# Another order of the last steps of each attention pass, on three engines

## The edit

TensorE turns the feed-forward input ahead of slot NT, which holds the last `pv_` and the second last `wo_`; before, it did so behind that slot. ScalarE copies the output of the second last P times V (`ot_(T - 1, 2)`) ahead of the second weight piece and of P's four copies, and scales the feed-forward input ahead of the last output copy. VectorE splits the first half of the feed-forward input ahead of slot NT and the second half behind it.

```diff
@@ tensor_program, pass_A
                 iteration(NIT - 1)
+                ffn_first()
                 slot(NT, 0)
-                ffn_first()
                 slot(NT + 1, 1)
@@ scalar_program, pass_A
                 sc_(T, 3, 0)
                 sc_(T, 3, 1)
+                ot_(T - 1, 2)
                 w1_piece(1)
                 pt_(T, 3, 0)
                 pt_(T, 3, 1)
                 pt_(T, 3, 2)
                 pt_(T, 3, 3)
-                ot_(T - 1, 2)
                 w1_piece(2)
                 w1_piece(3)
-                slot(NT, 0)
+                return lambda: slot(NT, 0)
@@ scalar_program, ffn
                 if not joined:
                     tr(0, 0)
                 if l0:
+                    last_output()
                     prep_w2(pas)
                     next_loads()
                 rest()
@@ vector_program, pass_A
                 w1_piece(3)
-                slot(NT, 0)
                 e.wait_ge(s_plAD[0], NT * (run + 1) + OFF)
                 e.wait_ge(s_plAD[1], NT * (run + 1) + OFF)
-                ffn_first()
+                ffn_first(0)
+                slot(NT, 0)
+                ffn_first(1)
                 slot(NT + 1, 1)
@@ vector_program, ffn
-                def tr(n, par):
+                def tr(n, par, halves=range(KD)):
                     G = G0 + n
-                    for k in range(KD):
+                    for k in halves:
...
                 if l0:
-                    return norm, first, rest, finish
+                    return norm, lambda k: tr(0, 0, (k,)), rest, finish
```

More of the change, by code:

```diff
@@ L1423, in loads_F, with ffn @@
                 prep['B'] += 2 + 2 * CF
-            def ffn(pas, cb, l0, final=False, next_loads=None, more=False, follow=None):
+            def ffn(pas, cb, l0, final=False, next_loads=None, more=False, follow=None, last_output=None):
                 ternary, joined = l0 and pas == NRUN - 1, pas == NRUN
@@ L1726, in scalar_program @@
                     loads_B(l)
-                    pass_A(run)
-                    ffn(run, CH * GRP * run, True, next_loads=following, more=more, follow=linear_begin if run == DEPTH - 1 else None)
+                    last_output = pass_A(run)
+                    ffn(run, CH * GRP * run, True, next_loads=following, more=more, follow=linear_begin if run == DEPTH - 1 else None, last_output=last_output)
                 if c == 0:
```

## What the kernel has to compute

```python
def _layer(x, wqkv, qs, ksc, wo, lg, lb, w1, b1, w2, b2):
    h = shift_token(x)
    q, k, v = jnp.split(h @ wqkv, 3, axis=-1)
    ...                                   # heads, l2norm, rotary
    o = local_attention(q, k, v)          # softmax over 256 keys, window 128
    x = x + o @ wo
    h = shift_token(x)
    h = (h - mu) / jnp.sqrt(var + 1e-05) * lg + lb
    a, g = jnp.split(h @ w1 + b1, 2, axis=-1)
    return x + (a * gelu(g)) @ w2 + b2

x = x + 0.5 * _L0_ffn_ref(_layernorm(x), ...)     # two layers
x = x + _L0_attn_ref(_layernorm(x), ...)
x = x + 0.5 * _L0_ffn_ref(_layernorm(x), ...)     # two layers
x = x + 0.5 * _L1_ffn_ref(_layernorm(x), ...)
x = x + _L1_attn_ref(_layernorm(x), ...)
x = x + 0.5 * _L1_ffn_ref(_layernorm(x), ...)
```

## The kernel as it stood

| what | value |
|---|---|
| time, median of 3 runs | 3074.22 us (3072.13 to 3074.41) |
| profiled execution, its own time | 3073.63 us |
| its span | 3071.7 us |
| TensorE busy | 2927.1 us, 95% |
| VectorE busy | 2340.4 us, 76% |
| ScalarE busy | 1745.9 us, 57% |
| GpSimd busy | 1655.8 us, 54% |
| chain that ended last | TensorE 82%, VectorE 7%, issue 4%, GpSimd 3% |

### Profiler output for the unedited kernel

One profiled execution on the slowest core, in us unless ns is written; L12 is line 12 of the kernel. 1 busy time (PEld: TensorE's weight loads), 2 busy tenths in 40 slices (PEclk: granted clock), 3 DMA queues, 4 the chain that ended last, 5 costly groups with the idle time before them and its releaser, 6 DMA issues.

```text
span 3071.7 us, 95309 instructions
## 1 busy us (share of the span) xinstructions
PE 2927.1 (95%) x34258; PEld 2561.2 (83%) x34258; DVE 2340.4 (76%) x6543; ACT 1745.9 (57%) x4596; POOL 1655.8 (54%) x1836
## 2 busy tenths in 40 slices
PE   6999989989999999998999989989999899999899
PEld 5888878878887888887888878878888788888788
DVE  6888777677777787877677777767777788777766
ACT  4777742267777224775777762257777422554345
POOL 7778830078886224334788851057888345227610
PEclk9999999999999999999999999999999999999999
DMA  4211121021111101000211121012111200100001
GB/s 141 71 45 45 45 82 31 24 62 43 42 39 39 44 20 43 12 11 26 64 42 39 39 87 32 24 32 69 41 40 44 62 21 7 28 1 1 1 15 41
DMA packets 178759, 122.62 MB, mean 40 GB/s; under 512 B 27532, under 2 KB 175336, under 8 KB 178024
## 3 DMA queue, kind: packets, MB, share of 16 engines
q1 hardware_dynamic: 177432, 117.77, 14.3%
q10 hardware_dynamic: 1104, 1.90, 0.2%
HBM read 48.29 MB, written 20.98 MB: 23 GB/s over the span
## 4 chain that ended last, share of the span: by engine, by line
PE 82%; DVE 7%; issue 4%; POOL 3%; DMA 1%; ACT 1%; SPq 1%; DVEq 0%; POOLq 0%; ACTq 0%
PE bank L377 7%; PE bank L379 7%; PE bank L378 7%; PE pair_bank L561 6%; PE scores L522 5%; PE scores L377 4%; PE scores L378 4%; PE scores L379 4%; PE bank L492 3%; PE pair_bank L377 2%; PE pair_bank L788 2%; PE pair_bank L787 2%; PE pair_bank L786 2%; PE scores L732 2%; PE scores L731 2%
## 5 line engine op out<-in xcount | busy, mean ns | idle before, releaser
L2736 POOL TENSOR_TENSOR prob<-prob,rsum 128x384 f32<-128x384 f32 x512 | 457.4, 922 | 254.6 <-DVE rsum L1925 254.6
L1261 ACT ACTIVATE prob<-prob,nmax 128x192 f32<-128x192 f32 x1024 | 452.1, 444 | 158.5 <-DVE nmax L1919 158.5
L1463 ACT ACTIVATE gate<-scores,bias 128x512 f32<-128x512 f32 x192 | 132.4, 690 | 511.9 <-PE scores L379 511.9
L2723 POOL TENSOR_TENSOR rn<-ss,mhalf 128x16 f32<-128x16 f32 x128 | 375.3, 2932 | 10.7
L2704 POOL TENSOR_TENSOR rstd<-meanvar,eps 128x4 f32<-128x4 f32 x48 | 11.0, 230 | 624.1 <-DVE meanvar L1850 624.1
L377 PE MATMUL bank<-wqkv_hi,hT_hi 128*128 128x512 f32 x768 | 335.1, 436 | 8.0 <-DVE hT_lo L1858 3.7
L2730 POOL TENSOR_TENSOR qk<-rot_t 128x512 f32<-128x512 f32 x256 | 322.6, 1280 | 19.4 <-DVE ss L1892 12.7
L1919 DVE CUSTOM_DVE_ANT_0 prob<-scores,masks,rn 128x192 f32<-128x192 f32 x768 | 267.5, 414 | 65.6 <-PE scores L522 65.2
L379 PE MATMUL bank<-wqkv_hi,hT_lo 128*128 128x512 f32 x768 | 305.2, 397 | 0.2 <-issue 0.2
L378 PE MATMUL bank<-wqkv_lo,hT_hi 128*128 128x512 f32 x768 | 303.1, 395 | 0.0
L1268 ACT ACTIVATE probT<-scores 128x384 f32<-128x384 f32 x512 | 225.3, 497 | 10.7 <-PE scores L540 10.7
(11 more groups left out here) (347 smaller groups left out, 9530.9 us busy)
## 6 DMA issues: line engine op xcount, KB each, us to landing
Vlo<-V SPq DMA_DIRECT2D x256, 64.0 KB, 2.0
Vhi<-V SPq DMA_DIRECT2D x256, 64.0 KB, 2.0
H<-Y SPq DMA_DIRECT2D x128, 64.0 KB, 1.8
H<-ya SPq DMA_DIRECT2D x128, 64.0 KB, 1.8
yb<-Y SPq DMA_DIRECT2D x128, 64.0 KB, 1.6
HB<-Y SPq DMA_DIRECT2D x32, 256.0 KB, 2.8
HB<-yb SPq DMA_DIRECT2D x32, 256.0 KB, 3.1
raw<-in_L_ffn_wqkv SPq DMA_DIRECT2D x4, 1536.0 KB
```

The lines of the kernel that those rows point to most:

```text
L1261: e.activation(pb, pb, ACT.Exp, bias=nm[r][:, x:x + 1], scale=-1.0, accum_out=sums[r][:, x:x + 1]).then_inc(s_acEX[gi], 1)
L2723: e.tensor_tensor(rn[u][:, :], ss[u % 2][:, :], mhalf[:, :], ALU.pow).then_inc(s_plRN, 1)
L2736: e.tensor_tensor(pair, pair, rs[:, 2 * gi:2 * gi + 2].unsqueeze(2).to_broadcast([P, 2, KW]), ALU.mult).then_inc(s_plPN[gi], 1)
```

## Timing with the edit

The kernel needs nearly the same time, 0.34% less.

The changed kernel takes 3062.78 us (median of 8 runs, 3059.8 to 3065.76); the kernel before, timed beside it, 3073.25 us. The ratio is 0.9966, with a 95% interval of 0.9955 to 0.9977: faster by 10.5 us. A second comparison on another chip gave 3060.65 against 3076.18 us, ratio 0.9951 (0.9937 to 0.9965).

What follows compares the result with a forecast made beforehand. TensorE, busy 95% of the span, was taken as the bound, with only its idle to win: 3 x 1.1 us plus 0.4 us in the first pass made 3.7 us, so 3070.5 us, range 3064 to 3077.

Steps and rivals of the forecast that it cites:

- its sum: Over the four pass ends: 1.1 us for each of three passes plus 0.4 us in the first, 3.7 us in all.
- What bounds it: Whole kernel: TensorE, busy 95% of the span, so a change of order wins only its idle, 15.6 us at pass ends.
- P times V starts about 0.7 us earlier: Last P times V of a pass: early copy removes the 2.43 us idle, turns put at 1.7 us fill the stretch.
- Nothing is won by taking the turns from behind the second last projection: Behind that projection: copy, difference and add still follow one another, so TensorE's idle grows from 1.05 to about 2.0 us.
- The 0.42 us ahead of the first weight product goes: Feed-forward's start: this idle vanishes, as VectorE's first half split is done beforehand and the second fits beside the last projection.
- Only 0.4 us in the first pass: First pass end: the projection before ends late and delays early copy, weight piece and P's copies; 0.4 us expected.
- the way to 3080 us: Feed-forward's start: the new 2.0 us idle lets the clock fall, 2 to 3 us more per pass, about 10 us.
- the way to 3064 us: Pass ends: the opposite case, a shorter stretch at half clock, would give about 3064 us.
- The hold-up itself: First pass end: the late projection before holds up ScalarE's early copy, and with it the weight piece and P's copies.

Runs made afterwards that it cites:

- the changed kernel's second profile: The changed kernel, nothing altered, profiled again when run beside the one with the copy put back; the profiled execution took 3065.74 us.
- spare turns: Kernel before, with the eight turns of the feed-forward input done one extra time, unread, ahead of the last P times V: 3069.35 us against 3071.99, ratio 0.9988.

## Afterwards

### Why the direction was right and the size wrong

The main cause of the 10.5 us is that ScalarE copies the second last attention output ahead of a 1.25 us weight piece and of P's four copies. TensorE's last P times V hung on that copy through VectorE's difference and residual add, and idled 2.43 us. With this copy alone moved, the kernel took 3065.2 us against 3071.99. With it alone put back in the changed kernel it took 3067.17 us against 3060.65. In pass ends at full clock throughout (called undisturbed below), it is worth 1.3 to 1.5 us, which makes 5 to 6 us in four passes. The rest is mostly time at TensorE's half clock that no longer falls on the pass ends. How large the copy's share is depends on what else is moved: with TensorE's eight turns (transposes) of the feed-forward input alone moved, the kernel took 3066.75 us against 3071.99, nearly the same gain, and the copy on top of that took it to 3064.19, 2.6 us more. The copy won more than the turns in either order, 6.8 or 2.6 us against 5.2 or 1.0.

The step of the forecast that failed is its sum: it gave the earlier P times V 0.7 us per pass, and 0.4 us for the whole first pass, where the traces show 0.8 to 1.6 us and 2.2 to 2.6 us; and it put the change of the clock at nothing, which the pass ends show at some 3 to 5 us. It gave a chance of 0.56 to a time within 0.2% of the kernel before; the measured one is 0.34% shorter.

- **What bounds it.** The forecast said that TensorE is the bound and that only its idle at the pass ends can be won. That held: TensorE's matmuls are the same, and the four pass ends, followed from the first score of the last tile to the turns of the feed-forward's second group, became 10.3 us shorter. But not only idle was won: TensorE's busy time fell by 3.6 us too, from shorter half-clock stretches.
- **P times V starts about 0.7 us earlier.** The path was right and the term too small. From the last turned P to P times V it was 2.43 us in each pass and became 0.85, 1.62, 0.85 and 1.39 us, so 1.6, 0.8, 1.6 and 1.0 us were won. The forecast took the 1.04 us of turns as 1.7 us everywhere, for a clock at half; they took 1.90 and 1.67 us in the second and fourth pass, but 1.04 us in the first and third. It also left out that the turns start before the last turned P has drained.
- **Nothing is won by taking the turns from behind the second last projection.** Right. TensorE's wait there grew from 1.05 to 1.92 us (about 2.0 forecast), as copy, difference and add follow one another whatever TensorE does. With the turns alone moved, the undisturbed pass end stayed at 19.19 us.
- **The 0.42 us ahead of the first weight product goes.** It goes, and at full clock the first weight product starts 3.4 us behind the second last projection instead of 4.0 (3.8 and 3.6 us in the third and fourth pass, where the clock fell inside the stretch). But most is given back: in the first pass, the feed-forward's first group then waits 0.7 us for VectorE's normalised second group. Undisturbed and followed to that point, the kernel in which VectorE splits in halves is at most 0.2 us ahead of one that has the early copy and the early turns without the halves, no more than two profiles of one kernel differ by. The forecast didn't follow the time past the first product.
- **Only 0.4 us in the first pass.** This step failed. The forecast took the late end of the projection before, a stretch at half clock in that one trace, for a property of the order. In the changed kernel that stretch ran at full clock, and the first pass end (to the first weight product) fell from 19.66 to 17.08 us. Against the old order undisturbed, 19.19 us, it is 2.1 us shorter, and 1.6 us when followed to the second group (31.96 to 30.34). The hold-up itself is real, but small here: ScalarE's early copy waited 1.24 us for the projection, and TensorE only 0.4 us for the first copy of P. In the third pass, where the half clock fell on that projection, the same waits were 3.04 and 1.4 us; the pass end took 19.24 us, still less than the 20.71 of the kernel before.
- **The clock.** The sum left it out; the forecast named a falling clock at the feed-forward's start as the way to 3080 us, and a shorter half-clock stretch as the way to 3064 us. Both happened, and the second weighed more: in the second and the fourth pass end TensorE was at half clock for 10.2 us before, and in the changed kernel for 3.7 and 4.2 us before the first weight product and 3.1 and 2.6 us behind it. P times V and the projection behind it took 5.89, 4.89 and 5.65 us in passes two to four before and 3.4 us in each after. Part is given back: the turns of the feed-forward input themselves run at half clock in passes two and four (1.9 and 1.67 us), and in the third the half clock fell on an earlier projection (2.88 us against 1.68). That work in the idle does some of it, without any change of order, is shown by doing the eight turns twice, once for nothing, in the kernel before: 3069.35 us against 3071.99 (ratio 0.9988, 0.9979 to 0.9997), with a mean granted clock of 0.9914 over 11 executions against 0.9894 over 27, and the wait for the add unchanged in kind. It doesn't do it each time: in the third pass of that profile the clock stayed down for 6.8 us. The feared fall at the feed-forward's start did come, in three of four passes of this profile: over 5 us there the granted clock is 0.84, 0.92 and 0.89 in passes two to four, where the kernel before had 1.00. Behind the first weight product it costs 0.7, 0.3 and 0.5 us, by which the first group is longer than in the first pass, and not 2 to 3 us in each pass.

The corrected sum, followed to the feed-forward's second group: the order, copy and turns and halves together, gives 1.6 us in each of four passes, 6.5 us (1.4 and 5.8 us by the changed kernel's second profile). The excess of the four pass ends over four undisturbed ones was 9.6 us before (137.4 less four times 31.96, the undisturbed first pass end of the kernel with spare turns, which keeps the old order) and is 5.8 us after (127.1 less four times 30.34), which gives 3.8 us more (5.6 us by the second profile), for the larger part clock, as far as the traces show. Together 10.3 us, against 10.5 measured. That these agree so well is in part luck: this division rests on one profile of each kernel, and two executions of the changed kernel whose pass ends differ by 1.0 us differ by 5.9 us in time. The forecast of 3.7 us had about half of the first part and none of the second. Part of the 9.6 us before is not clock: in the third pass a transfer of the residual rows came late and TensorE waited 1.3 us for VectorE's input.

What stays open is the exact size of the clock's part. It varies between executions; the spare turns alone won between 0.9 and 6.5 us by their interval, and how the clock's part divides between copy and turns the runs don't tell. VectorE's halves are seen in the traces and not separated in the times, and ScalarE's scaling ahead of the last output copy was never run without them.

On the clock, the Trainium skill's page "TensorE: Matmul & The Clock Gate", section "What's actually happening", says that the slow level is the default and that activity releases it. The trace agrees in kind, not each time: in the second pass end the half clock lasted 10.2 us around the idle of 2.43 us, and 3.4 us with spare turns in it; but in the first pass end the clock was at 1.00 around the same idle.

### What to carry to other kernels

When an engine waits, follow the wait back to the position of the first link in its own engine's queue: here a 0.6 us copy stood behind 1.25 us of weight preparation that nobody was waiting for yet. Work that can be done at any time belongs in the bound engine's idle, but it brings forward only what doesn't hang on another engine's chain; its second effect, on TensorE's clock, is to be counted apart. Read a term from every instance of a repeated stage and not from one, because a stretch at half clock in one of them can look like a property of the order.

### What the runs showed of the hardware

TensorE was granted the lower level, 1.2 of 2.4 GHz, around idles of 2.4 us and less between dense work: before its stretch at 0.50 in the fourth pass end it had idled 1.57 us for P and once 0.29 us, and the idle of 2.43 us came only 2.6 us later. Where this falls isn't fixed by the program. The same kernel on the same inputs had a mean granted clock between 0.988 and 0.991 and times from 3068.54 to 3079.16 us in 27 executions; the slowest four were all at 0.988:

```
kernel before: time us and mean granted clock, the lowest five and the highest six of 27
3068.54 0.991   3068.95 0.990   3069.86 0.991   3070.11 0.990   3070.12 0.990
3075.54 0.989   3076.10 0.989   3077.10 0.988   3077.51 0.988   3078.53 0.988   3079.16 0.988
```

An identical program so differs by 10 us, the size of this change, and every other kernel of the runs above has the higher clock, 0.991 on average. Adding 32 turns, four times eight, to the bound engine made the kernel faster by 2.6 us (interval 0.9 to 6.5).
